# The H transposes of the first three graphs: TensorE through PSUM in place of the DMA queue

## The chip, the cores and the metric

One Trainium2 chip, one core. The metric is the device time of one execution in microseconds (us), lower is better. The kernel before took 455.36 us as the median of three runs (454.8 to 457.23).

## What is computed

32 independent graphs, each with 256 nodes and 256 features in fp32. Two layers with a residual and a layer norm behind each:

```
x = layernorm(x + hypergraph(x, adj));  x = layernorm(x + gcn(x, adj))
hypergraph: H = (adj != 0); conv(x, W) = D^-1 H B^-1 H^T (x W^T) + b, twice,
            relu and a layer norm (gamma, beta) between, + x at the end
            B = column sums of H, D = H times the first row of adj
gcn:        A = max(H, I), deg = row sums of A; tanh(deg^-1/2 A deg^-1/2 (x W) + b)
```

The kernel forms S = H B^-1 H^T once per graph, and both convolutions multiply by it. For S, and for the gcn, it needs H with rows and columns exchanged, called HT.

## The kernel before, in words

A graph's work is spread over several slots t. In slot t each engine does its parts for several graphs at once (for instance HT of graph t+3, S of graph t+1 on TensorE), in an order written out by hand; semaphores alone connect the engines. Slots -4 to 5 are written out, a loop unrolled by four follows, and the last slots are written out again. There are no planner and no due times: each engine runs its list in order. fp32 products are split in three fp32r products (hi and lo parts), so each tensor has a hi part, written by ScalarE, and a lo part, written by VectorE or GpSimd.

The path of one graph g, with the lines that matter here:

- SP, the only DMA queue of the kernel, loads adj (L191), two small columns wd_t (L194, L198) and x (L199) four slots ahead. In `load_x` it waits for `v_h` of the graph before (L197).
- VectorE makes Hb, 0 or 1 in bf16 (L537).
- SP issues two DMA transposes, HTb from Hb (L240), at the end of the same slot. Behind them on SP stand the next slot's loads, in the first slots also W1, W2, gamma, beta (L211 to L214, slot -2) and b1, b2, b, W (L217 to L220, slot -1).
- ScalarE copies HTb to HT in fp32r with the row sums cnt as a by-product (L389), then xhi (L403). GpSimd works out 1/cnt (L330 to L334), ScalarE and GpSimd scale HT to HBhi (L409) and HBlo (L277).
- TensorE makes S (L754), evicted as Shi (L367) and Slo (L596); then U = x^T S (L732, PSUM bank 1), evicted as uhi (L415) and ulo (L555); then R, whose two halves go to PSUM bank 1 (R1, L671) and bank 0 (R0, L677), with the bias added by VectorE as z (z1 L591, z0 L603); relu to v (L375, L384); four and four transposes of v (L704, L711), evicted as vhi (L395, L399) and vlo (L507, L515); then W = v G (L742). All products are recorded at the helper's line, L626.

Three once-only pieces stand in the early slots. W1 is transposed on TensorE (L641, slot 0) and split by ScalarE (L342) and VectorE (L451). The products of W2 with gamma and beta are made on VectorE (L442, slot -1, it waits for all of W2, gamma and beta, L439), centred (L457 to L464) and transposed on TensorE (L651, L655, slot 1, between R1 and R0 of graph 0), and evicted (L348, L351). VectorE waits for all of b1, b2, b and W (`wait_biases`, L447) just ahead of z1 of graph 0.

On VectorE the order around the change in slot -1 is: scalars of graph 0 (L493 to L495), the four products L442, Hb of graph 2 (L537), W1lo (L451), ulo of graph 0 (L555), the centring (L457 to L464), a max on HT of graph 1 (L577), `wait_biases`, z1, Slo of graph 1, z0. On ScalarE: relu of z1 (L375), Whi, Ghi, bW_b (L346 to L351), relu of z0 (L384), HT of graph 2 (L389), vhi.

Of the kernel before, what the change touches and what calls it, by code (L numbers as in the profile page):

```python
# [7 lines left out]
BF16 = mybir.dt.bfloat16  # L8
ALU = mybir.AluOpType
ACT = mybir.ActivationFunctionType  # L10
# [2 lines left out]
TINY = 1.2e-38  # L13
AHEAD, BEHIND = 4, 4
PEELED = 6
UNROLL = 4


def bass_resnorm_graph_layers(nc, x, adj, W1, b1, gamma, beta, W2, b2, W, b, out):
    NG, C, D = x.shape  # L20
    DH = W1.shape[0]
    P = 128
    CT, DT, HT_ = C // P, D // P, DH // P
# [6 lines left out]
    def live(t, off):  # L30

        return not isinstance(t, int) or 0 <= t + off < NG

    def once(t, at, step):

        if isinstance(t, int) and t == at:
            step()
# [21 lines left out]
    with ctx:  # L59
# [3 lines left out]
        def sem(name):  # L63
            return ctx.enter_context(nc.semaphore(name))


        ident_bf = sb("ident_bf", [P, P], BF16)
# [22 lines left out]
        Hb = sb("Hb", [P, 2, CT, C], BF16)  # L90
        HTb = sb("HTb", [P, 2, CT, C], BF16)
        HT = sb("HT", [P, 4, CT, C], F32R)
# [41 lines left out]
        ps = ctx.enter_context(nc.psum_tensor("ps", [P, 8, 512], F32))  # L134
        R_BANK, V_BANK = (0, 1), (0, 7)
        S_BANK, U_BANK, Z_BANK = (2, 3), 1, 6
        Y_BANK, A_BANK, W_BANK = 5, 4, 7
        G_BANK, B_BANK = (4, 5), 6


        s_w1, s_w2, s_wb = sem("w1_in"), sem("w2_gamma_beta_in"), sem("w_and_biases_in")
        s_adj = [sem(f"adj_in{j}") for j in range(4)]
        s_x = [sem(f"x_in{j}") for j in range(4)]
        s_wd = [sem(f"wd_in{j}") for j in range(4)]
        s_ht = [sem(f"ht_transposed{j}") for j in range(2)]
        s_out = [sem(f"out_stored{j}") for j in range(2)]
        s_id0, s_id = sem("ident_zeroed"), sem("consts_made")
        w1_ps, w1_hi, w1_lo = sem("w1t_in_psum"), sem("w1_hi"), sem("w1_lo")
# [10 lines left out]
        a_ht, a_hb, a_s, a_u, a_x = (  # L159
            sem(n) for n in ("ht_ready", "hb_hi", "s_hi", "u_hi", "x_hi"))  # L160
# [5 lines left out]
        v_h, v_sc, v_s, v_at, v_u = (  # L166
            sem(n) for n in ("h_ready", "scalars_read", "s_lo", "at_ready", "u_lo"))
        v_z0, v_z1, v_v0, v_v1, v_bnv0 = (
            sem(n) for n in ("z_biased0", "z_biased1", "v_lo0", "v_lo1", "v_bn0"))
# [18 lines left out]
        @block.sync  # L188
        def _(sp):
            def load_adj(g, j):  # L190
                sp.dma_start(adj_t[:, j], adj[g].rearrange("(t p) c -> p t c", p=P)).then_inc(s_adj[j], 16)  # L191

            def load_x(g, j):
                sp.dma_start(wd_t[:, j, 0], adj[g, 0].rearrange("(t p) -> p t", p=P),  # L194
                             allow_slow_non_contiguous=True).then_inc(s_wd[j], 16)
                if live(g, -1):
                    sp.wait_ge(v_h, g)  # L197
                sp.dma_start(wd_t[:, j, 1], diag_of(g), allow_slow_non_contiguous=True).then_inc(s_wd[j], 16)  # L198
                sp.dma_start(x_t[:, j], x[g].rearrange("(t p) c -> p t c", p=P)).then_inc(s_x[j], 16)  # L199

            def diag_of(g):
                flat = adj[g].rearrange("a b -> (a b)")

                return bass.AP(tensor=flat.tensor, offset=flat.offset, ap=[[C + 1, P], [(C + 1) * P, CT]])

            def row(vec, n, copies=1):

                return bass.AP(tensor=vec.tensor, offset=vec.offset, ap=[[0, P]] + [[0, copies]] * (copies > 1) + [[1, n]])

            def load_w1_w2():  # L210
                sp.dma_start(W1n, W1.rearrange("(t p) d -> p t d", p=P)).then_inc(s_w1, 16)  # L211
                sp.dma_start(W2n, W2.rearrange("(t p) d -> p t d", p=P)).then_inc(s_w2, 16)
                sp.dma_start(gamma_b, row(gamma, DH)).then_inc(s_w2, 16)
                sp.dma_start(beta_b, row(beta, DH)).then_inc(s_w2, 16)  # L214

            def load_rest():
                sp.dma_start(b1_b[:], row(b1, DH)).then_inc(s_wb, 16)  # L217
                sp.dma_start(b2_b[:], row(b2, D, CT)).then_inc(s_wb, 16)
                sp.dma_start(bL_b[:], row(b, D)).then_inc(s_wb, 16)
                sp.dma_start(Wn[:], W.rearrange("(t p) d -> p t d", p=P)).then_inc(s_wb, 16)  # L220

            def slot(t, k):
                once(t, -2, load_w1_w2)
                once(t, -1, load_rest)
                if live(t, 4):
                    g, j = t + 4, k
                    if live(g, -4):
                        sp.wait_ge(v_h, g - 3)
                    load_adj(g, j)
                if live(t, 4):  # L230
                    g, j = t + 4, k
                    if live(g, -4):
                        sp.wait_ge(v_xb, g - 3)
                    load_x(g, j)
                if live(t, 3):
                    g, j2 = t + 3, (k + 1) % 2
                    if not live(t, 4):
                        sp.wait_ge(v_h, g + 1)
                    for c in range(CT):
                        sp.dma_start_transpose(HTb[:, j2, :, c * P:(c + 1) * P], Hb[:, j2, c]).then_inc(s_ht[j2], 16)  # L240
                if live(t, -4):
                    g, j2 = t - 4, k % 2
                    sp.wait_ge(a_o, g + 1)
                    sp.dma_start(out[g].rearrange("(t p) c -> p t c", p=P), out_t[:, j2]).then_inc(s_out[j2], 16)

            run_slots(sp, slot)
            for j in range(2):
                sp.wait_ge(s_out[j], 16 * NG // 2)
# [90 lines left out]
        def _(act):  # L339
# [13 lines left out]
            def slot(t, k):  # L353
                if live(t, -1):
                    g, j, j2 = t - 1, (k + 3) % 4, (k + 1) % 2
                    act.wait_ge(a_x1, g + 1)
                    for c in range(CT):
                        last = nc.scalar.activation(xdhi[:, j2, c], x1[:, j, c], ACT.Copy, scale=sc[:, j, 2 + c:3 + c])  # L358
                    last.then_inc(a_xd, 1)
                if live(t, 0):  # L360
                    g, j2 = t, k % 2
                    act.wait_ge(v_w, g + 1)
                    nc.scalar.copy(hwhi[:, j2], hw[:, j2]).then_inc(a_w, 1)  # L363
                if live(t, 2):
                    g, j = t + 2, (k + 2) % 4
                    act.wait_ge(p_s, g + 1)
                    nc.scalar.copy(Shi[:, j], ps[:, S_BANK[0]:S_BANK[0] + 2, 0:C]).then_inc(a_s, 1)  # L367
                if live(t, -2):
                    g, j2 = t - 2, k % 2
                    act.wait_ge(v_a, g + 1)  # L370
                    nc.scalar.activation(th[:, j2], a_pre[:, j2], ACT.Tanh).then_inc(a_th, 1)  # L371
                if live(t, 1):
                    g, j2 = t + 1, (k + 1) % 2
                    act.wait_ge(v_z1, g + 1)
                    nc.scalar.activation(v[:, j2, 1], z[:, j2, 1], ACT.Relu).then_inc(a_relu1, 1)  # L375
                if live(t, -1):
                    g, j2 = t - 1, (k + 1) % 2
# [3 lines left out]
                if live(t, 1):  # L381
                    g, j2 = t + 1, (k + 1) % 2
                    act.wait_ge(v_z0, g + 1)
                    nc.scalar.activation(v[:, j2, 0], z[:, j2, 0], ACT.Relu).then_inc(a_relu0, 1)  # L384
                if live(t, 3):
                    g, j, j2 = t + 3, (k + 3) % 4, (k + 1) % 2
                    act.wait_ge(s_ht[j2], (g - j2) * 16 + 32)
                    for e in range(CT):
                        last = nc.scalar.activation(HT[:, j, e], HTb[:, j2, e], ACT.Copy,  # L389
                                                    accum_out=cnt[:, j2, e:e + 1])  # L390
                    last.then_inc(a_ht, 1)
                if live(t, 1):
                    g, j2 = t + 1, (k + 1) % 2
                    act.wait_ge(p_v0, g + 1)
                    nc.scalar.copy(vhi[:, j2, 0:2].rearrange("p t c -> p (t c)"), ps[:, V_BANK[0]]).then_inc(a_v0, 1)  # L395
                if live(t, 1):
                    g, j2 = t + 1, (k + 1) % 2
                    act.wait_ge(p_v1, g + 1)
                    nc.scalar.copy(vhi[:, j2, 2:4].rearrange("p t c -> p (t c)"), ps[:, V_BANK[1]]).then_inc(a_v1, 1)  # L399
                if live(t, 3):  # L400
                    g, j, j2 = t + 3, (k + 3) % 4, (k + 1) % 2
# [3 lines left out]
                if live(t, 3):  # L405
                    g, j, j2 = t + 3, (k + 3) % 4, (k + 1) % 2
                    act.wait_ge(g_behi, g + 1)
                    for e in range(CT):
                        last = nc.scalar.activation(HBhi[:, j2, e, 0:C], HT[:, j, e].bitcast(F32), ACT.Copy,  # L409
                                                    scale=Behi[:, j2, e:e + 1].bitcast(F32))  # L410
                    last.then_inc(a_hb, 1)
                if live(t, 2):
                    g, j2 = t + 2, k % 2
                    act.wait_ge(p_u, g + 1)
                    nc.scalar.copy(uhi[:, j2].rearrange("p t c -> p (t c)"), ps[:, U_BANK]).then_inc(a_u, 1)  # L415
                if live(t, -3):
                    g, j2 = t - 3, (k + 1) % 2
# [3 lines left out]
                    for c in range(CT):  # L421
                        last = nc.scalar.activation(out_t[:, j2, c], res[:, j2, c], ACT.Identity,  # L422
                                                    bias=nb_o[:, j2, c:c + 1], scale=rs_o[:, j2, c:c + 1])
# [196 lines left out]
        def _(pe):  # L620
# [45 lines left out]
            def slot(t, k):  # L666
# [22 lines left out]
                if live(t, -2):  # L689
# [6 lines left out]
                                             lambda q: hwhi[:, j2, q], lambda q: hwlo[:, j2, q]), CT)  # L696
                    last.then_inc(p_y, 1)
                once(t, -1, wait_constants)
                if live(t, -1):
                    g, j2 = t - 1, (k + 1) % 2  # L700
                    pe.wait_ge(a_relu0, g + 1)
                    for h in range(2):
                        for c in range(CT):
                            last = nc.tensor.transpose(ps[:, V_BANK[0], h * C + c * P:h * C + (c + 1) * P],  # L704
                                                       v[:, j2, c, h * P:(h + 1) * P], ident[:])
                    last.then_inc(p_v0, 1)
# [17 lines left out]
                if live(t, 0):  # L724
                    g, j, j2 = t, k, k % 2
                    pe.wait_ge(g_x, g + 1)
                    pe.wait_ge(v_s, g + 1)
                    if live(g, -1):
                        pe.wait_ge(v_z1, g)
                    for d in range(DT):  # L730
                        cs = slice(d * P, (d + 1) * P)
                        last = product(ps[:, U_BANK, d * C:(d + 1) * C],  # L732
                                       three(lambda q: xhi[:, j2, q, cs], lambda q: xlo[:, j2, q, cs],
                                             lambda q: Shi[:, j, q], lambda q: Slo[:, j, q]), CT)
                    last.then_inc(p_u, 1)
# [48 lines left out]
```

## Time and profile before

| | |
|---|---|
| runs, median (lowest, highest) | 455.36 us (454.8, 457.23) |
| the profiled execution | 455.31 us, its span 453.5 us |
| busy: PE, PE weight load, DVE, ACT, POOL | 92%, 87%, 90%, 73%, 83% |
| DMA, share of 16 engines | 27.9% |
| granted TensorE clock, mean | 0.976 |

PE is TensorE, DVE VectorE, ACT ScalarE, POOL GpSimd, SPq the issuing of DMAs by SyncE. Times in rows are microseconds from the start of the span. A line of the timeline has start, length, engine, line, operation, output<-input, shapes and count, and in brackets how long the engine sat idle before it and what ended that. A chain row names what the end of the program hangs on, followed backwards.

### The profile page before, as it was taken

The page shows a single profiled execution, that of the slowest core. Times are in us where ns is not written, and L with a number is a line of the kernel's source. Part 1 is how long each engine was busy: PE and PEld are TensorE (multiplying, and loading weights), DVE is VectorE, ACT ScalarE, POOL GpSimd, SP SyncE. Part 2 cuts the span into 40 slices and gives each one's busy share as a digit, 9 for nine tenths or more (in the row PEclk, how much of TensorE's full clock was granted, in tenths as well). Part 3 has the DMA queues.
Part 4 walks back from the last instruction along what each step waited for, and adds up shares of the span by engine and source line. Part 5 has one row for each costly group of instructions (what it writes and reads, how often), then busy time and mean ns, then how long its engine had stood idle before and what let it go on. Part 6 is the DMA issues. An engine that isn't in the chain of part 4 may idle for free.

```text
span 453.5 us, 9634 instructions
## 1 busy us (share of the span) xinstructions
PE 416.4 (92%) x3092; PEld 396.7 (87%) x3092; DVE 406.7 (90%) x1072; ACT 329.8 (73%) x709; POOL 375.1 (83%) x719
## 2 busy tenths in 40 slices
PE   0589999999999999999999999999999999999741
PEld 0568999999999999999999999999999999999731
DVE  0588899999999999999999999999999999999751
ACT  2465666788778887778778788778877887776642
POOL 2536888998999999998999999998999999896543
PEclk9989999999999999999999999999999999999975
DMA  5842222232223233322222333322222332100002
GB/s 160 211 92 62 59 58 59 51 90 59 61 73 81 81 81 81 81 61 56 74 54 81 81 81 81 81 71 52 70 63 69 83 83 58 38 25 24 25 23 69
DMA packets 63896, 32.23 MB, mean 71 GB/s; under 512 B 37504, under 2 KB 63232, under 8 KB 63872
## 3 DMA queue, kind: packets, MB, share of 16 engines
q1 hardware_dynamic: 63872, 31.93, 27.9%
q8 instruction: 12, 0.20, 0.2%
q14 instruction: 12, 0.10, 0.1%
HBM read 19.33 MB, written 8.39 MB: 61 GB/s over the span
## 4 chain that ended last, share of the span: by engine, by line
PE 89%; DVE 3%; SPq 2%; POOL 2%; DMA 2%; ACT 1%; issue 1%; ACTq 0%; POOLq 0%
PE ps L626 82%; PE ps L704 3%; PE ps L711 3%; DMA HTb<-Hb 1%; SPq L240 1%; DMA adj_t<-in_adj_dram 1%; DVE y L486 1%; DVE bn_y L501 0%; DVE vlo L515 0%; POOL rs_o L324 0%; POOL hwlo L309 0%; POOL res L317 0%; ACT x L429 0%; PE ps L651 0%; SPq L199 0%
## 5 line engine op out<-in xcount | busy, mean ns | idle before, releaser
L309 POOL TENSOR_TENSOR hwlo<-hw,hwhi 128x512 fp32r<-128x512 f32 x32 | 47.7, 1492 | 15.4 <-ACT hwhi L363 15.4
L317 POOL TENSOR_TENSOR res<-x,th 128x512 f32<-128x512 f32 x32 | 41.6, 1301 | 8.4 <-ACT th L371 8.4
L429 ACT ACTIVATE x<-y,nb_y,rs_y 128x256 f32<-128x256 f32 x64 | 35.0, 594 | 15.3 <-POOL nb_y L287 15.2
L313 POOL TENSOR_TENSOR xlo<-x_t,xhi 128x512 fp32r<-128x512 f32 x32 | 42.5, 1329 | 0.0
L626 PE MATMUL ps<-Ghi,vhi 128*128 128x256 f32 x256 | 40.7, 281 | 1.7 <-DVE vlo L515 1.7
L626 PE MATMUL ps<-HBhi,HT 128*128 128x258 f32 x128 | 26.6, 290 | 16.5 <-POOL HBlo L277 12.6
L626 PE MATMUL ps<-Glo,vhi 128*128 128x256 f32 x256 | 40.8, 282 | 0.0
L626 PE MATMUL ps<-Ghi,vlo 128*128 128x256 f32 x256 | 40.8, 282 | 0.0
L626 PE MATMUL ps<-W1hi,uhi 128*128 128x512 f32 x128 | 40.4, 397 | 0.0
L626 PE MATMUL ps<-W1lo,uhi 128*128 128x512 f32 x128 | 40.3, 397 | 0.0
L626 PE MATMUL ps<-W1hi,ulo 128*128 128x512 f32 x128 | 40.2, 396 | 0.0
L422 ACT ACTIVATE out_t<-res,nb_o,rs_o 128x256 f32<-128x256 f32 x64 | 35.0, 597 | 4.6 <-POOL nb_o L326 4.5
L379 ACT CAST zhi<-ps 128x512 fp32r<-128x512 f32 x32 | 18.8, 587 | 25.1 <-PE ps L626 24.8
L626 PEld LDWEIGHTS ps<-Ghi,vhi 128*128 128x128 f32 x256 | 34.7, 189 | 2.3 <-DVE vlo L515 1.5
L583 DVE SCALAR_TENSOR_TENSOR xdlo<-x,sc,xdhi 128x256 fp32r<-128x256 f32 x64 | 34.4, 577 | 2.0 <-ACT xdhi L358 2.0
L375 ACT ACTIVATE v<-z 128x512 f32<-128x512 f32 x32 | 20.2, 633 | 20.9 <-DVE z L591 20.9
L277 POOL TENSOR_TENSOR HBlo<-HT,Belo 128x512 fp32r<-128x512 f32 x32 | 33.3, 1041 | 2.5
L626 PEld LDWEIGHTS ps<-HBhi,HT 128*128 128x128 f32 x128 | 20.3, 194 | 16.7 <-issue 12.6
L626 PEld LDWEIGHTS ps<-Glo,vhi 128*128 128x128 f32 x256 | 34.9, 188 | 0.0
L626 PEld LDWEIGHTS ps<-Ghi,vlo 128*128 128x128 f32 x256 | 34.8, 188 | 0.0
L409 ACT ACTIVATE HBhi<-HT,Behi 128x256 fp32r<-128x256 f32 x64 | 29.2, 504 | 6.7 <-POOL Behi L334 6.7
L415 ACT CAST uhi<-ps 128x512 fp32r<-128x512 f32 x32 | 18.8, 587 | 19.1 <-PE ps L626 19.1
(118 smaller groups left out, 1562.6 us busy)
## 6 DMA issues: line engine op xcount, KB each, us to landing
adj_t<-in_adj_dram SPq DMA_DIRECT2D x32, 256.0 KB, 2.9
x_t<-in_x_dram SPq DMA_DIRECT2D x32, 256.0 KB, 2.9
out_dram<-out_t SPq DMA_DIRECT2D x32, 256.0 KB, 2.2
wd_t<-in_adj_dram SPq DMA_DIRECT2D x64, 1.0 KB, 2.0
HTb<-Hb SPq DMA_TRANSPOSE x64, 2.7
z<-in_L_gnn_W_dram SPq DMA_DIRECT2D x2, 512.0 KB, 4.5
b_b<-in_L_gnn_b_dram SPq DMA_DIRECT2D x2, 256.0 KB, 6.0
x<-in_L_gnn_gamma_dram SPq DMA_DIRECT2D x1, 256.0 KB, 5.6
```

Of the source, the lines that this page charges most:

```text
L277: nc.gpsimd.tensor_tensor(HBlo[:, j2, :, 0:C], HT[:, j].bitcast(F32), Belo[:, j2].unsqueeze(2).to_broadcast([P, CT, C]), ALU.mult).then_in ...
L309: nc.gpsimd.tensor_tensor(hwlo[:, j2], hw[:, j2], hwhi[:, j2].bitcast(F32), ALU.subtract).then_inc(g_w, 1)
L313: nc.gpsimd.tensor_tensor(xlo[:, j2], x_t[:, j], xhi[:, j2].bitcast(F32), ALU.subtract).then_inc(g_x, 1)
L317: nc.gpsimd.tensor_tensor(res[:, j2], x1[:, j], th[:, j2], ALU.add).then_inc(g_res, 1)
L375: nc.scalar.activation(v[:, j2, 1], z[:, j2, 1], ACT.Relu).then_inc(a_relu1, 1)
L379: nc.scalar.copy(zhi[:, j2].rearrange("p t c -> p (t c)"), ps[:, Z_BANK]).then_inc(a_z, 1)
L409: last = nc.scalar.activation(HBhi[:, j2, e, 0:C], HT[:, j, e].bitcast(F32), ACT.Copy, scale=Behi[:, j2, e:e + 1].bitcast(F32))
L415: nc.scalar.copy(uhi[:, j2].rearrange("p t c -> p (t c)"), ps[:, U_BANK]).then_inc(a_u, 1)
L422: last = nc.scalar.activation(out_t[:, j2, c], res[:, j2, c], ACT.Identity, bias=nb_o[:, j2, c:c + 1], scale=rs_o[:, j2, c:c + 1])
L429: last = nc.scalar.activation(x1[:, j, c], y[:, j2, c], ACT.Identity, bias=nb_y[:, j2, c:c + 1], scale=rs_y[:, j2, c:c + 1])
L583: last = nc.vector.scalar_tensor_tensor(xdlo[:, j2, c], x1[:, j, c], sc[:, j, 2 + c:3 + c], xdhi[:, j2, c].bitcast(F32), ALU.mult, ALU.sub ...
L626: last = nc.tensor.matmul(out_ap, left(q), right(q), start=(n == 0), stop=(n == total - 1))
```

## The change

Graphs 0, 1 and 2 get HT by four 128x128 bf16 transposes on TensorE into PSUM bank 1, from where ScalarE makes HT; the other graphs keep the DMA. SP no longer waits for `v_h` in `load_x` of graphs 1 to 3 and issues no transposes for graphs 0 to 2. In TensorE's list the transposes of graph t+1 stand ahead of the transposes of v, that is ahead of S of graph 0 (slot -1), ahead of the W1 transposes and U of graph 0 (slot 0), and between R0 of graph 0 and its v transposes (slot 1). As bank 1 also holds U and R1, those of graph 1 wait for HT of graph 0 (`a_ht`), those of graph 2 for z1 of graph 0 (`v_z1`), and U of graphs 0 and 1 waits for HT of graphs 1 and 2.

```diff
+FIRST_BY_PE = 3
+    def by_pe(g):
+        return isinstance(g, int) and g < FIRST_BY_PE
...
-        Y_BANK, A_BANK, W_BANK = 5, 4, 7
+        Y_BANK, A_BANK, W_BANK, HT_BANK = 5, 4, 7, 1
+        psHT = ps[:, HT_BANK, 0:C].bitcast(BF16)
...
-        s_ht = [sem(f"ht_transposed{j}") for j in range(2)]
+        s_ht, p_ht = [sem(f"ht_transposed{j}") for j in range(2)], sem("ht_in_psum")
...
-                if live(g, -1):
+                if live(g, -1) and not by_pe(g - 1):
                     sp.wait_ge(v_h, g)
...
-                if live(t, 3):
+                if live(t, 3) and not by_pe(t + 3):
                     g, j2 = t + 3, (k + 1) % 2
...
-                    act.wait_ge(s_ht[j2], (g - j2) * 16 + 32)
+                    if by_pe(g):
+                        act.wait_ge(p_ht, g + 1)
+                    else:
+                        act.wait_ge(s_ht[j2], (g - 2 + j2) * 16)
                     for e in range(CT):
-                        last = nc.scalar.activation(HT[:, j, e], HTb[:, j2, e], ACT.Copy,
+                        source = psHT[:, e * C:(e + 1) * C] if by_pe(g) else HTb[:, j2, e]
+                        last = nc.scalar.activation(HT[:, j, e], source, ACT.Copy,
                                                     accum_out=cnt[:, j2, e:e + 1])
...
                 once(t, -1, wait_constants)
+                if live(t, 1) and by_pe(t + 1):
+                    g, j2 = t + 1, (k + 1) % 2
+                    pe.wait_ge(v_h, g + 1)
+                    if live(g, -2):
+                        pe.wait_ge(v_z1, g - 1)
+                    elif live(g, -1):
+                        pe.wait_ge(a_ht, g)
+                    for e in range(CT):
+                        for c in range(CT):
+                            last = nc.tensor.transpose(psHT[:, e * C + c * P:e * C + (c + 1) * P],
+                                                       Hb[:, j2, c, e * P:(e + 1) * P], ident_bf[:])
+                    last.then_inc(p_ht, 1)
...
                     pe.wait_ge(v_s, g + 1)
-                    if live(g, -1):
+                    if by_pe(g + 1):
+                        pe.wait_ge(a_ht, g + 2)
+                    elif live(g, -1):
                         pe.wait_ge(v_z1, g)
```

## Rows read from the trace of the kernel before

**Rows 1.** The page, the chain that ended last, by line.
```profile
PE ps L626 82%; PE ps L704 3%; PE ps L711 3%; DMA HTb<-Hb 1%; SPq L240 1%; DMA adj_t<-in_adj_dram 1%; DVE y L486 1%; DVE bn_y L501 0%; DVE vlo L515 0%; POOL rs_o L324 0%; POOL hwlo L309 0%; POOL res L317 0%; ACT x L429 0%; PE ps L651 0%; SPq L199 0%
```
**Rows 2.** Windows, one steady slot: length, busy (count) of PE, PEld, DVE, ACT, POOL, clock, DMA, GB/s.
```profile
67.29:79.94 12.65, 12.65 (x98) 12.16 (x98) 12.29 (x35) 9.13 (x21) 10.81 (x20) 1.00 0.24 53
```
**Rows 3.** Timeline, graph 0 from Hb to U.
```profile
3.58 0.43 DVE L537 TENSOR_SCALAR Hb<-adj_t 128x512 bf16<-128x512 f32 x1 [3.58 <-DMA adj_t<-in_adj_dram]
...
4.96 2.56 SPq L240 DMA_TRANSPOSE HTb<-Hb  x2
...
8.68 0.42 ACT L389 ACTIVATE HT<-HTb 128x256 fp32r<-128x256 bf16 x1 [6.66 <-DMA HTb<-Hb]
...
12.62 0.77 PE L626 MATMUL ps<-HBhi,HT 128*128 128x258 f32 x2 [12.62 <-POOL HBlo L277]
...
14.47 1.62 PE L641 MATMUL ps<-ident,z 128*128 128x128 f32 x8
...
16.17 0.47 PE L626 MATMUL ps<-Shi,xhi 128*128 128x256 f32 x2
```
**Rows 4.** Timeline, from the second graph's transposes to R1 of graph 0.
```profile
11.76 2.70 SPq L240 DMA_TRANSPOSE HTb<-Hb  x2
...
16.13 0.69 DVE L442 SCALAR_TENSOR_TENSOR th<-z,x 128x512 f32<-128x512 f32 x1
...
17.62 0.42 ACT L389 ACTIVATE HT<-HTb 128x256 fp32r<-128x256 bf16 x1 [2.32 <-DMA HTb<-Hb]
...
19.98 1.22 DVE L451 TENSOR_TENSOR W1lo<-ps,W1hi 128x1024 fp32r<-128x1024 f32 x1 [0.97 <-ACT W1hi L342]
...
21.55 0.69 DVE L555 TENSOR_TENSOR ulo<-ps,uhi 128x512 fp32r<-128x512 f32 x1 [0.35 <-ACT uhi L415]
...
21.75 0.48 PE L626 MATMUL ps<-HBhi,HT 128*128 128x258 f32 x2 [3.92 <-ACT HBhi L409]
...
22.99 1.06 PE L626 MATMUL ps<-W1hi,uhi 128*128 128x512 f32 x2
```
**Rows 5.** Timeline, from the centring's end to the first W product.
```profile
24.65 0.41 DVE L577 TENSOR_TENSOR HT<-HT,ident 128x256 fp32r<-128x256 f32 x1
...
25.86 0.75 DVE L591 SCALAR_TENSOR_TENSOR z<-ps,Dn,b_b 128x512 f32<-128x512 f32 x1 [0.80 <-issue]
...
26.64 0.63 ACT L375 ACTIVATE v<-z 128x512 f32<-128x512 f32 x1 [2.82 <-DVE z L591]
...
26.96 0.71 PE L626 MATMUL ps<-W1hi,uhi 128*128 128x512 f32 x2
...
28.59 0.37 ACT L351 COPY bW_b<-ps 128x256 f32<-128x256 f32 x1
28.64 0.75 DVE L603 SCALAR_TENSOR_TENSOR z<-ps,Dn,b_b 128x512 f32<-128x512 f32 x1 [1.43 <-PE ps L626]
...
29.42 0.63 ACT L384 ACTIVATE v<-z 128x512 f32<-128x512 f32 x1 [0.46 <-DVE z L603]
...
33.26 0.71 PE L626 MATMUL ps<-Ghi,vhi 128*128 128x256 f32 x4 [0.63 <-DVE vlo L515]
```
**Rows 6.** Timeline of SP, the issue of beta and of W.
```profile
9.25 0.43 SPq L214 DMA_DIRECT2D x<-in_L_gnn_beta_dram  x1
...
16.11 0.43 SPq L220 DMA_DIRECT2D Wn<-in_L_gnn_W_dram  x1
```
**Rows 7.** DMA issues: line engine op xcount, KB each, median us from issue to landing.
```profile
x<-in_L_gnn_beta_dram SPq DMA_DIRECT2D x1, 256.0 KB, 6.1
...
Wn<-in_L_gnn_W_dram SPq DMA_DIRECT2D x1, 256.0 KB, 8.4
```
**Rows 8.** Windows of the start, columns as in the steady slot's.
```profile
8.00:9.00 1.00, 0.00 (x0) 0.00 (x0) 0.00 (x0) 0.32 (x1) 0.00 (x0) 1.00 0.03 4
...
18.00:21.00 3.00, 0.00 (x0) 0.00 (x0) 2.03 (x6) 2.80 (x9) 2.08 (x6) 1.00 0.42 82
...
23.00:24.00 1.00, 1.00 (x4) 0.81 (x4) 1.00 (x3) 0.59 (x1) 1.00 (x2) 0.50 1.15 343
```

## The prediction

> **What bounds the kernel now.** I read the chain that ended last first: 82% of the span is TensorE's products and another 6% its transposes of v [rows 1]. A window over one slot deep in the run says the same: 12.65 us long, TensorE busy 12.65, VectorE 12.29, DMA at 0.24 [rows 2]. Nothing that the change touches lies in there: `by_pe` is true only for graph numbers known while the program is built, and HT of graphs 0 to 2 is made in slots -3 to -1, which are written out. So the steady slots and the tail keep their lengths, and all that can move is the moment at which TensorE's unbroken work begins. That is the first W product, at 33.26 [rows 5]. From there each engine's list and each wait is as before, so what W gains the end gains.
>
> I then read the timeline from 0 to 33 us as a story of waits. Graph 0: Hb is ready at 4.01, but SP issues its loads ahead and comes to the transposes at 4.96, and ScalarE gets to HT only at 8.68, after 6.66 us of idling [rows 3]. Graph 1: its transposes are issued at 11.76, behind W1, W2, gamma, beta and four loads; ScalarE idles again and makes HT at 17.62, and W1hi, HBhi and uhi stand behind it in its list, so W1lo on VectorE starts at 19.98 and ulo at 21.55 [rows 4]. These two landings are the places that the change goes for. The third transposes are no bound: ScalarE has its relu in front of that HT.
>
> **The change, part by part.**
>
> *HT of graph 0.* Removed: SP's wait and issue, and the landing. Added: four bf16 transposes on an idle TensorE. No bf16 transpose is in the trace; the nearest row is eight fp32 ones in 1.62 us at the start of the run [rows 3]. Between 0.4 us (half of four such, as the data are half as wide) and 1.6 (as much as the eight), I take 0.9 with the start of the first. HT then begins at 4.01 + 0.9 = 4.9 in place of 8.68. ScalarE's read from PSUM I price as the read from SBUF, 0.42; ScalarE is idle around it. S of graph 0 followed HT by 12.62 - 8.68 = 3.94 us; it now starts at about 8.9. The Trainium skill (VectorE: DVE Perf Modes, The three transpose paths) gives 390 ns for a 128x128 bf16 transpose on TensorE and 1309 ns by DMA; the four would be 1.56 us, an estimate, and S would start at 9.5; no run here shows that figure yet.
>
> *HT of graph 1.* Its transposes come behind S of graph 0 on TensorE (0.8 us, in front of the W1 transposes), so U of graph 0, which was 16.17 - 12.62 = 3.55 behind S, starts at 8.9 + 3.55 + 0.8 = 13.2. The new wait of U for HT of graph 1 costs nothing: Shi leaves ScalarE at about 11.6, HT is done near 12.4, under the W1 transposes. ScalarE then runs W1hi, HBhi and uhi without the DMA wait, and has uhi by 15.7.
>
> *What is late next: VectorE, and then the loads.* Its four products L442 need beta. Beta was issued at 9.25 and landed 6.1 later, at 15.35 [rows 6, 7]; the products started at 16.13. SP drops two transposes, 2.56 us, ahead of W1 [rows 3], so W1 to beta are issued that much sooner, but into a queue that still works on x of graph 1. The DMA engines stood at 0.03 from 8 to 9 us [rows 8], which is the gap that closes. I take 2.5 us: beta lands at 12.8. Then by durations: four times 0.69, Hb 0.43, W1lo 1.22, and ulo starts at 12.8 + 4.4 = 17.2, ends 17.9 [rows 3, 4]. R1 starts there, 5.1 us before 22.99. S of graph 1, about 1.2 us from about 15.5, fits in front.
>
> *z1.* Three things must be there. R1: 25.86 - 22.99 = 2.87 after its start, 20.8. VectorE: the centring and the max took from 22.24 (end of ulo) to 25.06 [rows 4, 5], so 17.9 + 2.8 = 20.7. And the biases: W landed at 16.11 + 8.4 = 24.5 [rows 6, 7], which the old kernel met with over 1 us to spare. Here the four transposes of graphs 0 and 1 left SP's list ahead of it, 2.56 + 2.70 = 5.3 us of issue [rows 3, 4]. If issue were all, W would land at 19.2. But many of these loads are held by the DMA engines: 0.42 of them busy at 82 GB/s from 18 to 21 us, while b1, b2, b and W were being loaded [rows 8]; there is no issue gap to close there. If only the gap at 8 to 9 and as much again closed, it would be 22.5. I take 21.3, nearer the second, since most of the loads' time is engine time. So z1 starts at 21.4, 4.5 us earlier, held by a load, not by the transposes any more.
>
> *To W.* Relu of z1 started 0.78 behind z1, and ScalarE was busy from there to the end of bW_b, 28.96 - 26.64 = 2.32: relu of z0 can start at 21.4 + 0.8 + 2.3 = 24.5. The other way to it is z0: 28.64 - 22.99 = 5.65 behind R1, 23.55, plus 0.78 gives 24.3 [rows 4, 5]. ScalarE ends last: 24.5 against 29.42. W was 33.26 - 29.42 = 3.84 behind relu of z0; it starts at 28.3, **5.0 us earlier**. The third graph's four transposes (0.8 us) lie between R0 and the v transposes, while TensorE waits for relu of z0 for more than that; without that cover they would cost 0.8. U of graph 1, with its new wait for HT of graph 2, is asked for behind the v transposes, and HT follows relu of z0 by about half a microsecond as before: at most 0.2, under W's wait for vlo.
>
> *The other edits.* The wait counts for later graphs are other constants, or other arithmetic on a loop register, on a ScalarE that is 73% busy: nothing. The dropped waits of graphs 2 and 3 in `load_x` only let loads go sooner. Nothing moves past POOL.
>
> The sum against the profiled execution: 455.31 - 5.0 = 450.3 us (span 448.5). Its time is 0.05 from the median of the runs, so the same number stands for the median. A measurement can tell some 0.5% from no change, 2.3 us.
>
> **The rivals.**
>
> *A. The TensorE clock takes back half.* After 3.92 us of idling TensorE's clock was granted at 0.50 in 23 to 24 us [rows 4, 8], 1.2 in place of 2.4 GHz. R1 at that level took 2.87 to its reader, R0 at the upper 28.64 - 26.96 = 1.68, so a product of six costs 1.2 more. The new order has other gaps: about 1.3 us ahead of S of graph 1, and 1 to 2 ahead of the v transposes. If the drop falls on W of graph 0, 24 matmuls of half the width, two such products, it costs 2.4: 452.7. The Trainium skill (TensorE: Matmul & The Clock Gate, Part 1) has the clock fall back to its lower level when TensorE idles, and the trace agrees. Against A: the gaps are shorter than the one that cost the clock, and the total idle is less. 0.12.
>
> *B. The loads do not come earlier.* If the DMA engines, not SP, bound them, beta and W land at 15.35 and 24.5 as before. The products then start at 16.1, ulo about 1.6 sooner because W1hi is ready, z1 at 24.5, 1.4 sooner: 453.9, no change by the 0.5%. For it: shares above 1 in 23 to 24. Against: the 0.03 at 8 to 9 [rows 8]. 0.06.
>
> *C. The queue jams, and it is slower.* SP now issues some twenty loads without a pause. If what lies between beta and W (graph 2's adj and x, the biases, W; 1.4 MB) goes at the 82 GB/s of 18 to 21 us [rows 8], it needs 17.3 us and W lands at 30.1; z1 waits for it, and each microsecond past 21.3 is one on the total. It is slower than before from a landing at 26.3, measurably from 28.6; here 450.3 + 8.8 = 459.1. Against it: that rate was seen only on the broadcast loads, not on adj and x. 0.03.
>
> That the change does nothing is ruled out by the written-out slots.
>
> **How the numbers follow.** The forecast has 0.79, A 0.12, B 0.06, C 0.03. Its own bounds: W landing at 22.5 gives 451.5, at 19.2 leaves z0 as the bound, W at 28.1, a gain of 5.1; with R1 at the upper clock and beta 0.8 sooner the W product starts near 26.8, a gain of 6.4. The range is 448.8 to 453.0: it takes in A and leaves out B and C. Faster by over 0.5% is the forecast, A, and little of B: 0.91; same 0.07; slower 0.02.
>
> **What would show it.** In the profile after: no DMA transposes before graph 3; HT of graph 0 near 4.9, S near 8.9, L442 at 12.6 to 13, R1 near 17.9, z1 near 21.4 with VectorE idle ahead of it though R1 is done, relu of z0 right behind bW_b, W near 28.3, and steady slots of 12.65. Wrong would be: L442 at 16 (B), W landing after 26 (C), granted 0.50 on W (A), a z1 that waits for TensorE, or a steady slot of another length.

## The result and the profile after

The changed kernel took 450.24 us (median of 8 runs, 449.4 to 452.98) against 456.18 for the kernel before (8 runs, 454.8 to 457.6): ratio 0.9877, 95% interval 0.9849 to 0.9906. The profiled execution took 450.27 us with a span of 448.5, against 455.31 and 453.5. So the medians lie 5.9 us apart and the profiled executions 5.0: the kernel before, at 455.36 in the three runs that the forecast was set against, has a higher median here, and the account below goes by the profiled executions.

The chain that ended last, by line, from the page of the changed kernel (lines are 6 to 24 higher than before: L626 is L636, L704 L726, L711 L733):

```profile
PE ps L636 84%; PE ps L726 3%; PE ps L733 3%; DMA adj_t<-in_adj_dram 1%; DVE y L496 1%; DVE bn_y L511 0%; DVE vlo L525 0%; PE ps L651 0%; DVE xdlo L593 0%; POOL rs_o L330 0%; POOL res L323 0%; ACT x L439 0%; PE ps L718 0%; POOL HBlo L283 0%; ACT W1hi L348 0%
```

`DMA HTb<-Hb` and `SPq L240`, which stood in the chain before [rows 1], have left it. A steady slot is what it was [rows 2], busy times to the hundredth. The granted clock of 0.50 at the start is there again, and begins a little sooner in the list: before, S of graph 1 started at the upper clock (0.48 for its first pair [rows 4]) and the clock fell under it; now all of S and the first part of R1 run at the lower one. Windows, with the columns of the rows ahead of the prediction:

```profile
62.35:75.00 12.65, 12.65 (x99) 12.16 (x98) 12.29 (x35) 9.13 (x21) 10.81 (x20) 1.00 0.24 53
...
18.00:19.00 1.00, 1.00 (x5) 0.73 (x5) 1.00 (x3) 0.14 (x1) 1.00 (x2) 0.50 1.11 362
```

The timeline of the changed kernel, from the first transposes to the first W product, in three parts. L718 are the new transposes, L399 is HT, L283 HBlo, L452 the products for G:

```profile
4.19 0.58 PE L718 MATMUL ps<-ident_bf,Hb 128*128 128x128 bf16 x4 [4.19 <-DVE Hb L547]
...
4.81 0.38 ACT L399 ACTIVATE HT<-ps 128x256 fp32r<-128x256 bf16 x1 [2.78 <-PE ps L718]
...
8.94 0.77 PE L636 MATMUL ps<-HBhi,HT 128*128 128x258 f32 x2 [4.17 <-POOL HBlo L283]
...
10.80 0.65 PE L718 MATMUL ps<-ident_bf,Hb 128*128 128x128 bf16 x4
...
11.52 0.39 ACT L399 ACTIVATE HT<-ps 128x256 fp32r<-128x256 bf16 x1
...
13.24 0.69 DVE L452 SCALAR_TENSOR_TENSOR th<-z,x 128x512 f32<-128x512 f32 x1 [0.70 <-DMA x<-in_L_gnn_beta_dram]
...
13.49 0.49 POOL L340 TENSOR_TENSOR Behi<-Be,ones_sq 128x2 fp32r<-128x2 f32 x1
...
15.29 1.38 POOL L283 TENSOR_TENSOR HBlo<-HT,Belo 128x512 fp32r<-128x512 f32 x1
...
15.70 1.26 DVE L547 TENSOR_SCALAR Hb<-adj_t 128x512 bf16<-128x512 f32 x1
...
16.77 0.77 PE L636 MATMUL ps<-HBhi,HT 128*128 128x258 f32 x2 [2.16 <-issue]
...
18.83 1.19 PE L636 MATMUL ps<-W1hi,uhi 128*128 128x512 f32 x2
...
21.07 0.75 DVE L601 SCALAR_TENSOR_TENSOR z<-ps,Dn,b_b 128x512 f32<-128x512 f32 x1
...
23.72 0.75 DVE L613 SCALAR_TENSOR_TENSOR z<-ps,Dn,b_b 128x512 f32<-128x512 f32 x1 [1.30 <-PE ps L636]
...
24.50 0.63 ACT L390 ACTIVATE v<-z 128x512 f32<-128x512 f32 x1 [0.32 <-DVE z L613]
...
28.33 0.71 PE L636 MATMUL ps<-Ghi,vhi 128*128 128x256 f32 x4 [0.63 <-DVE vlo L525]
```

Against [rows 3 to 5]: HT of graph 0 is 3.87 us earlier, HT of graph 1 6.10, R1 4.16, z1 4.79, z0 4.92, relu of z0 4.92, and the first W product 4.93. From there to the end of the span it is 420.2 us in both kernels: the whole gain is made before W. The brackets are the thing to read: z1 has none, so VectorE came to it straight from its own work (R1 had ended at 20.96, 0.1 us ahead of z1); z0 waited 1.30 for TensorE; relu of z0 waited 0.32 for z0.

The biases were not what held z1. W of the second layer landed at 11.67 + 7.5 = 19.2, 1.9 us ahead of z1. Issue on SP's timeline, then the DMA issues with microseconds to landing, both of the changed kernel:

```profile
11.67 0.52 SPq L226 DMA_DIRECT2D Wn<-in_L_gnn_W_dram  x1
```

```profile
Wn<-in_L_gnn_W_dram SPq DMA_DIRECT2D x1, 256.0 KB, 7.5
```

### The profile page after: what moved, and what is told of

Its sections match the earlier page's. It is cut to its first block, busy times and chain, and to the rows that moved or that the text cites. A ratio compares the mean times of both kernels' runs of the same rounds, so it can differ in the third digit from the quotient of the medians.

```text
span 448.5 us, 9650 instructions
## 1 busy us (share of the span) xinstructions
PE 417.6 (93%) x3104; PEld 397.9 (89%) x3104; DVE 406.4 (91%) x1072; ACT 329.5 (73%) x709; POOL 376.6 (84%) x719
## 4 chain that ended last, share of the span: by engine, by line
PE 91%; DVE 3%; POOL 2%; ACT 1%; issue 1%; DMA 1%; ACTq 0%; POOLq 0%
PE ps L636 84%; PE ps L726 3%; PE ps L733 3%; DMA adj_t<-in_adj_dram 1%; DVE y L496 1%; DVE bn_y L511 0%; DVE vlo L525 0%; PE ps L651 0%; DVE xdlo L593 0%; POOL rs_o L330 0%; POOL res L323 0%; ACT x L439 0%; PE ps L718 0%; POOL HBlo L283 0%; ACT W1hi L348 0%
## 5 line engine op out<-in xcount | busy, mean ns | idle before, releaser
L636 PE MATMUL ps<-Ghi,vhi 128*128 128x256 f32 x256 | 40.7, 281 | 1.7 <-DVE vlo L525 1.7
L636 PE MATMUL ps<-Ghi,vlo 128*128 128x256 f32 x256 | 40.8, 282 | 0.0
L636 PE MATMUL ps<-Glo,vhi 128*128 128x256 f32 x256 | 40.8, 282 | 0.0
L636 PE MATMUL ps<-W1hi,uhi 128*128 128x512 f32 x128 | 40.5, 398 | 0.0
L636 PE MATMUL ps<-W1lo,uhi 128*128 128x512 f32 x128 | 39.9, 393 | 0.0
L636 PE MATMUL ps<-W1hi,ulo 128*128 128x512 f32 x128 | 39.8, 392 | 0.0
L636 PEld LDWEIGHTS ps<-Ghi,vhi 128*128 128x128 f32 x256 | 34.7, 189 | 2.3 <-DVE vlo L525 1.5
L283 POOL TENSOR_TENSOR HBlo<-HT,Belo 128x512 fp32r<-128x512 f32 x32 | 33.6, 1051 | 2.5
L593 DVE SCALAR_TENSOR_TENSOR xdlo<-x,sc,xdhi 128x256 fp32r<-128x256 f32 x64 | 33.2, 559 | 2.0 <-ACT xdhi L364 2.0
L636 PEld LDWEIGHTS ps<-Glo,vhi 128*128 128x128 f32 x256 | 34.9, 188 | 0.0
L381 ACT ACTIVATE v<-z 128x512 f32<-128x512 f32 x32 | 20.3, 633 | 19.7 <-DVE z L601 19.7
L636 PEld LDWEIGHTS ps<-Ghi,vlo 128*128 128x128 f32 x256 | 34.8, 188 | 0.0
L636 PE MATMUL ps<-HBhi,HT 128*128 128x258 f32 x128 | 27.1, 294 | 6.3 <-POOL HBlo L283 4.2
L636 PE MATMUL ps<-HT,xdhi 128*128 128x256 f32 x128 | 26.2, 287 | 6.7 <-DVE xdlo L593 6.7
```

Source lines behind the costliest of these rows:

```text
L283: nc.gpsimd.tensor_tensor(HBlo[:, j2, :, 0:C], HT[:, j].bitcast(F32), Belo[:, j2].unsqueeze(2).to_broadcast([P, CT, C]), ALU.mult).then_in ...
L593: last = nc.vector.scalar_tensor_tensor(xdlo[:, j2, c], x1[:, j, c], sc[:, j, 2 + c:3 + c], xdhi[:, j2, c].bitcast(F32), ALU.mult, ALU.sub ...
L636: last = nc.tensor.matmul(out_ap, left(q), right(q), start=(n == 0), stop=(n == total - 1))
```

## The experiments

Each is a run on the chip beside runs of the kernel before. Medians of single kernels scatter by a microsecond or more, so I read the start of the first W product in the profile as well: "W at" below.

**One graph on TensorE.**

```diff
-FIRST_BY_PE = 3
+FIRST_BY_PE = 1
...
-                        act.wait_ge(s_ht[j2], (g - 2 + j2) * 16)
+                        act.wait_ge(s_ht[j2], (g + j2) * 16)
```

> The changed kernel with only graph 0's H transposed on TensorE; graphs 1 and 2 go by DMA again, graph 1's behind W1, W2, gamma, beta and graph 2's loads. My theory: both of the first two landings matter. Graph 1's transposes are issued at about 10 us (11.76 before) and land near 15.6, so HT of graph 1 comes near 15.7 us (11.5 with the change, 17.6 before) and the first W product near 31.5 (28.3 and 33.3): about 453.5 us, a third of the gain. Rival, graph 0 is all that matters: W at 28.3, 450.2 us. Rival, graph 1 is all that matters: W at 33.3, 455.5 us.

453.97 us (10 runs, 452.02 to 455.15), ratio 0.9952 (0.9927 to 0.9977), W at 30.46. Its timeline:

```profile
9.21 2.56 SPq L246 DMA_TRANSPOSE HTb<-Hb  x2
...
15.14 0.42 ACT L399 ACTIVATE HT<-HTb 128x256 fp32r<-128x256 bf16 x1 [3.51 <-DMA HTb<-Hb]
...
30.46 0.72 PE L636 MATMUL ps<-Ghi,vhi 128*128 128x256 f32 x4 [0.62 <-DVE vlo L525]
```

Both rivals fall: graph 0 alone gives 2.8 of the 4.93 us at W (33.26 to 30.46), graph 1 the other 2.1. (The profiled execution was the fastest of the ten; by the medians it is 2.1 of 5.9, a smaller share.) HT of graph 1 comes at 15.14, a little sooner than I had it, as its own transposes are issued 2.5 us sooner once those of graph 0 are gone; so at W graph 0's share was larger than the third that I expected.

**Two graphs on TensorE.**

```diff
-FIRST_BY_PE = 3
+FIRST_BY_PE = 2
...
-                        act.wait_ge(s_ht[j2], (g - 2 + j2) * 16)
+                        act.wait_ge(s_ht[j2], (g - j2) * 16)
```

> The changed kernel with graphs 0 and 1 on TensorE and graph 2 by DMA. My theory: graph 2's transposes are landed before ScalarE reaches that HT at 25.0 us (it has relu of z0 in front), so this is as fast as the change, 450.2 us, W near 28.2; the third graph's part of the change is worth nothing (0.2 at most). Rival: the two DMA transposes, issued behind some twenty loads and a wait for Hb of graph 2, land after 25.5 us and hold U of graph 1, W later by more than 0.5 us.

449.91 us (4 runs, 448.71 to 451.12), ratio 0.987 (0.9826 to 0.9914), W at 27.91. The third graph's part of the change bought nothing. W is 0.4 us sooner than in the changed kernel, 0.1 of it already at R1 and 0.3 from there to W, where the clock differs, as its timeline shows:

```profile
16.66 0.48 PE L636 MATMUL ps<-HBhi,HT 128*128 128x258 f32 x2 [2.44 <-issue]
...
18.71 0.71 PE L636 MATMUL ps<-W1hi,uhi 128*128 128x512 f32 x2 [0.85 <-DVE ulo L565]
...
20.91 0.75 DVE L601 SCALAR_TENSOR_TENSOR z<-ps,Dn,b_b 128x512 f32<-128x512 f32 x1
...
23.64 0.37 ACT L357 COPY bW_b<-ps 128x256 f32<-128x256 f32 x1
...
24.08 0.63 ACT L390 ACTIVATE v<-z 128x512 f32<-128x512 f32 x1
```

In this execution the clock did not fall behind the same gap, 2.44 us of idling: S's first pair took 0.48 in place of 0.77. R1 then waited for VectorE's ulo, and z1 again stood in VectorE's own list, with R1 done at 20.3. From the first product for G to z1 it is 7.8 us here and in the changed kernel, so VectorE holds z1 with either clock. Relu of z0 had no wait to show: bW_b ended at 24.01 and z0 at 24.04, so ScalarE, which the prediction had as the bound, and z0 come to it together.

**All by DMA, graph 1's transposes moved to the front of the queue.**

```diff
+                if isinstance(t, int) and t == -2:
+                    sp.wait_ge(v_h, 2)
+                    for c in range(CT):
+                        sp.dma_start_transpose(HTb[:, 1, :, c * P:(c + 1) * P], Hb[:, 1, c]).then_inc(s_ht[1], 16)
                 once(t, -2, load_w1_w2)
...
-                if live(t, 3):
+                if live(t, 3) and not (isinstance(t, int) and t == -2):
```

> The kernel before, all by DMA, with one thing moved: graph 1's two DMA transposes are issued ahead of W1, W2, gamma and beta instead of behind them. If what the change takes away is mainly the wait of graph 1's transposes behind those loads, this gets a good part of it without TensorE: HT of graph 1 at 15.3 us, right behind Shi. My theory: it does not, as the four transposes then push beta back by some 2.7 us and VectorE's products start at 18 to 19 us instead of 16.1, so R1 stays near 23 us and the time at 455 to 456 us. Rival, order was all: R1 near 20.5, 453 us.

457.34 us (10 runs, 456.07 to 458.39), ratio 1.0026 (1.0006 to 1.0046), W at 34.68: a loss of 0.3%, where I had expected no change. Its timeline:

```profile
7.64 2.53 SPq L226 DMA_TRANSPOSE HTb<-Hb  x2
...
15.38 0.42 ACT L393 ACTIVATE HT<-HTb 128x256 fp32r<-128x256 bf16 x1
...
17.52 0.69 DVE L446 SCALAR_TENSOR_TENSOR th<-z,x 128x512 f32<-128x512 f32 x1 [1.11 <-DMA x<-in_L_gnn_beta_dram]
...
23.10 1.19 PE L630 MATMUL ps<-W1hi,uhi 128*128 128x512 f32 x2 [1.47 <-DVE ulo L559]
```

HT of graph 1 is there 2.2 us sooner than before [rows 4], and R1 is not: the loads that the transposes pushed back now hold VectorE, whose products start 1.4 us later. Four DMA transposes need 5 us of SP's time wherever they stand, and changing their order alone gains nothing. R1 starts only 0.1 us later than before; the rest of the 1.4 us at W comes behind it, where the granted clock stayed at 0.50 until 28.5 us, under R1, the transposes of G and the start of R0 (R1 to R0 took 5.1 us in place of 4.0).

**SP's waits put back.**

```diff
-                if live(g, -1) and not by_pe(g - 1):
+                if live(g, -1):
                     sp.wait_ge(v_h, g)
```

> The changed kernel with SP's waits for Hb put back in the loads of graphs 1 to 3 (the first adds 0.3 us ahead of graph 1's second column, the third holds graph 3's x until Hb of graph 2, about 17 us). My theory: the waits themselves were worth 0.3 us at most, 450.2 to 450.6 us, beta landing 0.3 later. Rival: the dropped waits are a good part of the gain, 451.5 us or more.

451.48 us (5 runs, 450.28 to 452.75), ratio 0.9912 (0.9881 to 0.9942). The median lies above my 450.6 and meets the rival's 451.5, but the interval overlaps that of the change, and in the profile, which caught the fastest of the five, W stands at 28.25, 0.08 us ahead of the changed kernel's, with an equal span of 448.5. The trace shows no price for the waits; the medians leave 1.2 us open, and no run closes that.

**The biases late.**

```diff
-                once(t, -1, load_rest)
+                once(t, 0, load_rest)
```

> The changed kernel with the loads of b1, b2, b and W moved behind adj, columns and x of graph 3, in front of graph 4's adj. It tests the step of my prediction that has z1 of graph 0 held by the landing of W. In the changed kernel W landed at about 19.2 us and z1 started at 21.07. My theory now: there are 1.9 us of slack, W lands at 21.5 to 22.5 here, so z1 starts at the landing, 0.5 to 1.5 us later, and as relu of z0 had 0.3 of slack on ScalarE's side the first W product moves by 0.2 to 1.2 us: 450.5 to 451.4 us. Rival (landing held z1 already, as I predicted): every microsecond of the landing counts, 452.5 us or more. Rival: no effect, W lands before 21.

452.85 us (6 runs, 451.44 to 453.35), ratio 0.9913 (0.9889 to 0.9936), W at 29.80. W of the second layer, issued at 14.56, landed 8.7 later, at 23.26:

```profile
23.29 0.75 DVE L601 SCALAR_TENSOR_TENSOR z<-ps,Dn,b_b 128x512 f32<-128x512 f32 x1 [2.57 <-DMA Wn<-in_L_gnn_W_dram]
```

The landing moved by 4.1 us, z1 by 2.2 and the first W product by 1.5: 1.9 us of slack ahead of z1, and 0.7 behind it. It landed later than I expected, so both z1 and W moved more. This is what a z1 that is held by a load looks like, and the changed kernel has no such bracket. The median does lie where the rival had it, at 452.5 or more, but not for the rival's reason: of 4.1 us at the landing 1.5 arrived at W. The span is longer by 2.5; the other microsecond is in the tail, where the clock was granted at 0.50 in 426 to 428 us, a stage that ran at 1.00 in the changed kernel.

**The products late.**

```diff
-                once(t, -1, gamma_beta_products)
                 if live(t, 3):
...
+                once(t, -1, gamma_beta_products)
                 once(t, -1, centre_g)
```

> The changed kernel with VectorE's four products for G moved from before Hb of graph 2 to right before the centring, behind ulo of graph 0. It tests why GpSimd's chain for graph 1 and Hb of graph 2 took longer than in the kernel before (1/cnt to HBlo 4.2 us instead of 3.0, Hb 1.26 instead of 0.43). If it is the two engines working side by side, GpSimd's HBlo of graph 1 returns from 1.38 to about 1.05, the chain to about 3.2 us, S of graph 1 starts near 15.6 instead of 16.77. Rival: GpSimd is slowed by the loads that land then; the durations stay. In time: ulo is earlier but the centring and z1 later, as the products of 2.5 us stand in front of them: 450.5 to 452 us, VectorE being the bound for z1 in both orders.

452.47 us (6 runs, 450.92 to 453.56), ratio 0.9905 (0.9878 to 0.9931), W at 30.93. Timeline:

```profile
14.42 1.04 POOL L283 TENSOR_TENSOR HBlo<-HT,Belo 128x512 fp32r<-128x512 f32 x1
...
15.56 0.48 PE L636 MATMUL ps<-HBhi,HT 128*128 128x258 f32 x2 [0.82 <-ACT HBhi L419]
...
20.88 1.97 PE L661 MATMUL ps<-ident,th 128*128 128x128 f32 x8 [2.74 <-DVE th L471]
...
21.47 0.74 DVE L601 SCALAR_TENSOR_TENSOR z<-ps,Dn,b_b 128x512 f32<-128x512 f32 x1
...
23.36 1.20 PE L636 MATMUL ps<-W1hi,uhi 128*128 128x512 f32 x2
...
26.31 0.75 DVE L613 SCALAR_TENSOR_TENSOR z<-ps,Dn,b_b 128x512 f32<-128x512 f32 x1 [3.50 <-PE ps L636]
```

With VectorE's products out of the way GpSimd's HBlo is back at 1.04, although the loads land as before, and S of graph 1 starts 1.2 us sooner: the two engines slow each other. The total is longer by more than expected (450.5 to 452), and for another reason. z1 came only 0.4 us later. But R1 was now done at 18.1, and TensorE idled for 2.74 us until the centring; behind that gap the clock was granted at 0.50, and the transposes of G (L661) and R0 ran at it. A window:

```profile
21.00:26.00 5.00, 5.00 (x18) 4.16 (x18) 1.81 (x5) 2.32 (x4) 0.00 (x0) 0.50 0.00 0
```

In the changed kernel the same transposes start at 20.80, nearly the same moment, and at the upper clock. From them to R0 it is 2.48 us here and 1.24 there, from R0 to z0 2.95 and 1.68: 2.5 of the 2.6 us at W are the clock.

**The first gap filled, in the changed kernel and in the kernel before** (33 in place of 18 in the latter).

```diff
+                if isinstance(t, int) and t == 0:
+                    for _ in range(18):
+                        nc.tensor.matmul(ps[:, 6, 0:C], Shi[:, 0, 0, 0:P], Shi[:, 0, 0], start=True, stop=True)
                 if live(t, 1):
                     g, j, j2 = t + 1, (k + 1) % 4, (k + 1) % 2
                     pe.wait_ge(a_hb, g + 1)
```

> The changed kernel with 18 matmuls (nothing reads them) on TensorE between U of graph 0 and S of graph 1, where it idles for 2.2 us and then runs S and most of R1 at the lower granted clock, 0.50. Theory: the clock stays at 1.00, S takes 1.0 instead of 2.06 us and R1 1.4 instead of 2.1, but z1 is held by VectorE (centring and the max end at 21.07), and relu of z0 by ScalarE 0.3 us before z0: gain 0.3 us, 449.9 us. Rival: R1 held z0 and with it everything; the gain is 1.5 us, 448.7 us. Rival: the clock falls all the same, no change.

> The kernel before with 33 such matmuls in its gap of 4.06 us ahead of S of graph 1 (17.7 to 21.7 us). It prices rival A of the prediction, the slow clock, in the kernel before. Theory: S and R1 at the upper clock, z1 from 25.86 to 25.1 (VectorE's centring holds it then), relu of z0 about 0.8 to 1.2 us earlier: 454.4 to 454.8 us against 455.4 to 456. If the whole price of R1 and S counted it would be 2.2 us. Rival: nothing, as VectorE held z1 and z0 already.

The changed kernel: 450.36 us (5 runs, 449.61 to 450.82), ratio 0.9866 (0.9842 to 0.9889), W at 27.73. W is 0.6 us sooner, of which about half was there before R1 (18.55 against 18.83). From R1 to W it is 9.18 us here, 9.20 with two graphs on TensorE, and 9.50 in the changed kernel, so the lower clock costs 0.3 us. Nothing of it reaches the time, where I had expected 0.3; the tail took it back. The kernel before: 454.07 us (6 runs, 453.84 to 454.47), ratio 0.9949 (0.9929 to 0.9969), W at 31.86, 1.4 us sooner: somewhat more than expected (454.4 to 454.8). z1 at 24.86 met the expectation of 25.1.

Two windows of the filled changed kernel, one over the end of the filled gap and S and R1 behind it, one over a stage of the tail:

```profile
16.00:20.00 4.00, 2.83 (x16) 2.08 (x14) 3.89 (x6) 0.59 (x1) 3.07 (x5) 1.00 0.98 269
424.10:428.10 4.00, 3.97 (x21) 3.91 (x21) 2.07 (x5) 1.68 (x3) 2.45 (x6) 0.58 0.00 0
```

In the changed kernel itself the same stage of the tail ran at the upper clock and a later one at the lower:

```profile
418.78:430.80 12.02, 7.42 (x56) 6.81 (x56) 8.64 (x27) 5.70 (x11) 6.97 (x16) 1.00 0.13 44
430.80:440.80 10.00, 5.00 (x20) 4.42 (x20) 3.42 (x11) 3.74 (x8) 2.61 (x5) 0.66 0.08 26
```

**Both ends filled.** Two graphs on TensorE, the 18 matmuls above, and in the last slots:

```diff
+                    if isinstance(t, int) and t in (33, 34):
+                        for _ in range(14 if t == 33 else 38):
+                            nc.tensor.matmul(ps[:, 2, 0:C], Shi[:, 3, 0, 0:P], Shi[:, 3, 0], start=True, stop=True)
                     pe.wait_ge(v_xd, g + 1)
...
+                    if isinstance(t, int) and t == 34:
+                        for _ in range(12):
+                            nc.tensor.matmul(ps[:, 2, 0:C], Shi[:, 3, 0, 0:P], Shi[:, 3, 0], start=True, stop=True)
                     pe.wait_ge(v_z, g + 1)
```

> Graphs 0 and 1 by TensorE, graph 2 by DMA, and unread matmuls in four idle gaps of TensorE: 18 ahead of S of graph 1 and, in the last slots, 14 and 38 ahead of the two last products with HT and 12 ahead of the very last product. In the changed kernel's tail 20 matmuls (8 with HT, 12 with W) took 2.09 and 2.94 us at a granted clock of 0.50; at 1.00 they take 1.2 and 1.7. Theory: 0.4 us in the start and 2.1 in the tail, span near 446.0, 447.8 us. Rival: the clock falls as before and nothing is gained, 450. Rival: the unread matmuls run at the lower clock themselves, overrun the gaps and cost 1 to 3 us.

> The kernel before with the same unread matmuls in the tail and 33 ahead of S of graph 1. It asks what the change is worth when the clock is kept up in both kernels. Theory: W at 31.9 us as in the run that filled the first gap alone, the tail 2.1 us shorter, 452.0 us; the change with the same filling is then worth 4.1 us, not 5, as part of its gain was the shorter gap. Rival: the gain is the same 5.0 to 5.9 us with either clock.

> The changed kernel once more, beside the other two on the same chip. Expected 450.2 us, W at 28.3 us; where S and most of R1 of graph 1's stage run at the upper clock, W at 27.9.

The first: 447.49 us (5 runs, 446.61 to 447.65), ratio 0.9814 (0.9789 to 0.9839). This beats both kernels. Its tail, from the timeline (L694 and L743 are the unread matmuls):

```profile
427.30 4.71 PE L694 MATMUL ps<-Shi 128*128 128x256 f32 x38
432.42 0.51 PE L636 MATMUL ps<-HT,xdhi 128*128 128x256 f32 x2 [0.41 <-DVE xdlo L593]
...
433.45 1.60 PE L743 MATMUL ps<-Shi 128*128 128x256 f32 x12
435.02 0.51 PE L636 MATMUL ps<-Whi,zhi 128*128 128x256 f32 x2
```

In the changed kernel the same two products start with these rows:

```profile
432.93 0.79 PE L636 MATMUL ps<-HT,xdhi 128*128 128x256 f32 x2 [4.94 <-DVE xdlo L593]
...
436.41 0.80 PE L636 MATMUL ps<-Whi,zhi 128*128 128x256 f32 x2 [1.40 <-DVE zlo L489]
```

The kernel before, filled: 451.53 us (6 runs, 451.28 to 451.88), ratio 0.9912 (0.989 to 0.9934), W at 31.75. The changed kernel again: 450.33 us (6 runs, 449.56 to 452.33), ratio 0.9892 (0.9865 to 0.9919), W at 28.01, with S of graph 1 at the lower clock. The changed kernel's runs lie 3.6 and 2.8 us apart from lowest to highest, the filled one's 1.0. From W to the end of the span the filled kernel needs 445.9 - 27.88 = 418.0 us in place of 420.2: 2.2 us are the tail's clock; the kernel before, filled, needs 449.8 - 31.75 = 418.1 in place of 420.2. With the clock held up, the change (with two graphs) is worth 451.53 - 447.49 = 4.0 us, as expected; without, 4.7 to 5.9 by the medians.

## Why the prediction came out

The mechanism held in outline: the gain comes from the two early HTs and from the shorter DMA queue, it is complete at the first W product, and from there the span keeps its length, 420.2 us. How the gain splits between the landings and SP's time was not measured apart. But what holds z1 and relu of z0 was wrong, and R1 and the way from R1 to z0 were mis-sized, with errors of 0.9 and 0.8 us that cancelled. That the time came out within 0.1 us is therefore luck in part; the more so as the medians lie 5.9 us apart and not the forecast 5.0.

- **HT of graph 0** (predicted 4.9, measured 4.81), S (8.9 and 8.94), HT of graph 1 (near 12.4 done, 12.36): right. U of graph 0 came at 12.81, 0.4 ahead of my 13.2. From the end of Hb (4.05) to HT it took 0.76 us where I had 0.9; the row of four transposes is 0.58 long, about 150 ns each. That is far below the 1.56 that I worked out from the 390 ns of the Trainium skill (VectorE: DVE Perf Modes, The three transpose paths); no run here has one by itself.
- **Beta and the products** (12.8 predicted): beta was issued at 6.39, 2.9 us sooner, and took 6.8 us to land in place of 6.1, so it landed 2.2 sooner, where I had 2.5. The products started at the landing, at 13.24. That is 2.9 us sooner than before, as there VectorE's own list had held them for 0.8 behind the landing.
- **R1: missed by 0.9** (17.9 predicted, 18.83 measured). Half of that is the later landing. The other half is VectorE's list, 5.59 us from the first product to R1 where I had 5.1: I took the products and Hb from rows in which they did not meet GpSimd's chain. In the new order they do, and both get longer: Behi 0.49, HBlo 1.38, Hb 1.26 for a term of 0.43. The late products showed HBlo at 1.04 and S at 15.56. S itself I had at 1.2 us; at the lower clock it took 2.06 and ended just ahead of R1, which it did not hold: with the gap filled the products are 5.59 us ahead of R1 as well (12.96 and 18.55).
- **z1: the bound was wrong.** The prediction had it held by the landing of W at 21.3. W landed at 19.2, 5.3 us sooner (4.4 sooner issued, 0.9 sooner landed behind the issue), which is all of the SP time that had left the queue, where I had taken most of the loads' time for engine time. z1 came at 21.07 straight behind VectorE's own list, for which I had 20.7. "Each microsecond past 21.3 is one on the total" was too steep as well: with the biases late, 2.2 us at z1 became 1.5 at W.
- **z0 and relu.** From R1 to z0 I had 5.65 [rows 4, 5] and it took 4.89, as the clock came back inside R1. That returned 0.8 of the 0.9 that R1 had lost. Relu of z0 at 24.5 was right to the digit, but by z0 (24.47) and not by ScalarE (24.18). In the run with two graphs and in that with the gap filled, where the clock stayed up, the two come together; of the runs with the change only the late biases, where z0 ended at 25.53 and relu started at 26.29, have ScalarE as the bound.
- **Rival A** was half right: the clock does fall in the new gap, 2.2 us long, and takes S and half of R1, not W. Keeping it up there was worth 0.3 us at W, not 2.4, since VectorE stands right behind TensorE there. But a price of A's size is real: the late products paid 2.5 us when the lower clock fell on the transposes of G and R0. Rivals B and C fell: beta was issued and landed sooner, W of the second layer far from 26.

## What to carry to other kernels

A queue that issues in order charges each of its operations to all that stand behind it: what an early DMA transpose costs is not its landing alone but SP's 1.3 us for each, in front of the loads that the next engine waits for, and changing the order only changes who pays. Move off the queue the ones that someone waits for, here two graphs of three, and leave the others. Before an order is changed, ask which gap it opens on TensorE: the late products cost 2.6 us at W, and 2.5 of them were the clock behind such a gap. In a kernel whose middle is full, look at the ends: the clock in the tail was worth 2.2 us, nearly half of this change.

## What was not expected of the hardware

- **Two engines side by side.** VectorE's Hb took 1.26 us in place of 0.43 beside GpSimd's HBlo, and HBlo 1.38 in place of 1.04 beside VectorE's products. In the run with one graph, where they do not meet, they took 0.42 and 1.04; with the biases late it was the fourth product that met HBlo, and took 1.52 in place of 0.69. The Trainium skill (SBUF — State Buffer, Who interferes with whom) has the two share a port pair that one of them holds for a whole instruction, the other waiting; the rows fit: Hb started 0.4 us into HBlo and ended 0.3 us behind its end.
- **The clock's place is not the kernel's alone.** Ahead of S of graph 1 TensorE idled for 2.16 us in the changed kernel, 2.07 when it was run again and 2.44 with two graphs; its first pair of matmuls then took 0.77, 0.77 and 0.48 us. With the biases late the gap was 2.06 and the pair took 0.49; with the products late a gap of 2.74, ahead of the transposes of G, did bring the lower level. So the length of the gap does not say which level follows. In the tail the lower level fell on one stage in the changed kernel and on an earlier one as well with the first gap filled, which took 0.7 us more from W's start to the end (420.9 against 420.2). A saving of half a microsecond in the start can be lost there. What decides the place was not tried.
